# The first attention rewritten batch by batch, with the expert routing inside it and the routing's last small operations on GpSimd

**Profiler page.** How to read it: one execution, slowest core, us unless ns; L and a number is a source line. 1 busy time by engine, 2 the same in 40 slices (tenths; PEclk the granted TensorE clock), 3 DMA queues, 4 the chain that set the end, 5 groups by cost and what they waited for, 6 DMA issues and landing times. The chain is left out here.

```text
span 3196.4 us, 38289 instructions
## 1 busy us (share of the span) xinstructions
PE 2526.8 (79%) x14108; PEld 1708.2 (53%) x14125; DVE 1744.6 (55%) x3288; ACT 882.3 (28%) x1566; POOL 972.5 (30%) x542
## 2 busy tenths in 40 slices
PE   1856665543558999985699999999998866999998
PEld 1544443332555666662356666666665555566666
DVE  6499999997452222217356665665665435222221
ACT  0232222220351011101034444444443445101110
POOL 0156666664161111110323234233232016111111
PEclk6987788876759999997689999999999965999999
DMA  3000000000662233314755665566566054223331
GB/s 143 1 0 27 27 26 33 33 28 25 242 232 96 92 108 115 118 53 135 121 90 109 99 102 101 110 102 103 107 100 101 28 200 175 94 94 105 110 115 47
DMA packets 221389, 299.48 MB, mean 94 GB/s; under 512 B 20573, under 2 KB 195709, under 8 KB 218186
## 3 DMA queue, kind: packets, MB, share of 16 engines
q1 hardware_dynamic: 202122, 253.54, 32.2%
q0 software_dynamic: 12448, 32.64, 2.8%
q10 hardware_dynamic: 6688, 11.54, 1.0%
HBM read 197.09 MB, written 101.07 MB: 93 GB/s over the span
## 5 line engine op out<-in xcount | busy, mean ns | idle before, releaser
L1561 DVE TENSOR_REDUCE b_mneg<-b_p_s 128x1 f32<-128x512 f32 (+3 forms) x1024 | 416.8, 484 | 36.1 <-PE b_p_s L1735 36.1
L1433 ACT ACTIVATE b_pt<-b_p_t 128x512 f32<-128x512 f32 (+1 forms) x512 | 340.2, 703 | 290.4 <-PE b_p_t L1747 290.2
L1734 PE MATMUL b_p_s<-b_ks,b_qs 96*128 96x512 bf16 (+3 forms) x1024 | 242.5, 312 | 21.5 <-DMA b_ks<-parts 19.9
L1746 PE MATMUL b_p_t<-b_qs,b_ks 99*128 99x512 bf16 (+3 forms) x1024 | 233.3, 302 | 21.7 <-DVE b_xr L1523 13.9
L542 PE MATMUL a_p_c<-a_ident,a_grp 128*128 128x128 f32 x512 | 81.1, 314 | 214.2 <-DVE a_grp L440 214.2
L1079 PE MATMUL n_p_y<-n_w,n_hT 128*128 128x256 f32 x1024 | 225.0, 380 | 1.6 <-issue 1.0
L1079 PE MATMUL m_p_y<-m_w,m_hT 128*128 128x256 f32 x1024 | 225.0, 380 | 1.5 <-issue 0.8
L1070 PE MATMUL n_p_h<-n_xeT,n_w 128*128 128x512 f32 x512 | 224.3, 596 | 0.9 <-DVE n_xeT L964 0.9
L1070 PE MATMUL m_p_h<-m_xeT,m_w 128*128 128x512 f32 x512 | 224.0, 596 | 0.9 <-DVE m_xeT L964 0.9
L1079 PEld LDWEIGHTS n_p_y<-n_w,n_hT 128*128 128x128 f32 x1024 | 193.2, 190 | 30.9 <-issue 5.3
L1079 PEld LDWEIGHTS m_p_y<-m_w,m_hT 128*128 128x128 f32 x1024 | 193.2, 190 | 30.9 <-issue 5.3
(11 more groups left out here) (414 smaller groups left out, 4884.4 us busy)
## 6 DMA issues: line engine op xcount, KB each, us to landing
m_w<-in_L_ffn_w SPq DMA_DIRECT2D x32, 1024.0 KB, 8.6
n_w<-in_L_ffn_w SPq DMA_DIRECT2D x32, 1024.0 KB, 8.4
parts<-b_qp SPq DMA_DIRECT2D x16, 1536.0 KB, 6.1
b_qs<-parts SPq DMA_DIRECT2D x192, 128.0 KB, 4.6
b_ks<-parts SPq DMA_DIRECT2D x192, 128.0 KB, 7.4
rows<-m_ye ACTq DMA_DIRECT2D x16, 520.0 KB, 16.1
m_xe<-rows SPq DMA_DIRECT2D x16, 520.0 KB, 3.5
n_xe<-rows SPq DMA_DIRECT2D x16, 520.0 KB, 3.5
```

Of the source, the lines that this page charges most:

```text
L1433: nc.scalar.activation(pt[:, g, lo:hi], p_t[:, :, :].rearrange("p a n -> p (a n)")[:, lo:hi], ACT.Exp).then_inc(exp_ev, 1)
L1561: red = lambda i, src: V.tensor_reduce(to(i), src, AX.X, ALU.max, negate=True)
L1734: mm(p_s[:, m, lo:hi], query(i), keys(i), start=True, stop=False, skip_group_check=True)
L1746: mm(p_t[:, bank, lo:lo + SEQ - j * P], key(j), queries(j), start=True, stop=False, skip_group_check=True)
```

**Starting point.**

| what | value |
| --- | --- |
| time, median of three executions | 3196.31 us (3192.68 to 3197.04) |
| the profiled execution's own time | 3198.28 us |
| its span in the profile | 3196.4 us |
| mean granted TensorE clock | 0.881 |
| TensorE busy | 2526.8 us (79%) |
| VectorE busy | 1744.6 us (55%) |
| GpSimd busy | 972.5 us (30%) |
| ScalarE busy | 882.3 us (28%) |
| attention A and routing `m`, to the first read of the experts' tokens | 0 to 961.9 us |

**Reference program.**

```python
x = x + attn_a(layernorm(x))       # |i-j| <= 2, or i == 0, or j == 0
x = x + ffn(layernorm(x))          # below
x = x + attn_b(layernorm(x))       # causal, gated heads
x = x + ffn(layernorm(x))

# attn_a, 16 heads of 16 features
scores = einsum('bhid,bhjd->bhij', q, k) / 4
scores = where(local_mask | glob, scores, -1e9) + pos_bias
scores = where(scores < 0, -1e9, scores)
ctx = einsum('bhij,bhjd->bhid', softmax(scores), v)
return ctx @ wo.T + bo

# ffn
gate = softmax(xr @ Wg); idx = argmax(gate); gates_s = gate[idx]
loc = rank of the token among those of its expert;  valid = loc < 512
y = relu(x_of_expert @ w1[e]) @ w2[e]
return y * gates_s * valid
```

**Change tried.**

`stage_a` is replaced by a new one that works batch by batch with the features in the partitions and the 512 tokens in the free dimension. The products of queries with the five shifted keys are one instruction per half of the features, read from the accumulator of the projection; TensorE sums them by head with 0/1 matrices into a 128x448 tile of scores, and spreads the weights over the features again with other 0/1 matrices; VectorE multiplies them with the values, ScalarE those of token 0 and of the mean, and GpSimd adds the seven products up. The routing that stood in stage `m` is part of the same loop: the rows stay in on-chip memory, and each batch is normalised, routed and scattered in the loop. Parts of up to five and six batches are at work in one turn of the loop, which is unrolled. The routing's small operations behind the rank (capacity, address, gate, number) are on GpSimd. Behind a barrier follows `stage_experts`, the second half of `stage_moe`; its tokens and weights are loaded after the barrier. Attention B and stage `n` are as they were. The tables for both were adapted.

```diff
-def stage_a(nc, x, wq, bq, wk, bk, wv, bv, wo, bo, band_bias, first_bias, out):
...
+def stage_a(nc, x, wq, bq, wk, bk, wv, bv, wo, bo, tab, wg, tok, rows, out, taken, spare):
...
+        prod = sb("prod", [P, DC, OFF + 2, SEQ])
+        pv = sb("pv", [P, DC, OFF + 2, SEQ])
...
+            for e in range(EXPERTS):
+                sp.dma_start(rows_v[e], zero[:, :].unsqueeze(1).to_broadcast([P, ET, PAY])).then_inc(zeroed, 16)
...
+            def sums(b, c):
+                pool.wait_ge(pv_act, 4 * b + 2 * c + 2)
+                wait(pool, o_ps, 2 * b)
+                ch.then(pool.tensor_tensor(pv[:, c, 0:2, :], pv[:, c, 0:2, :], pv[:, c, 2:4, :], ALU.add))
+                ch.then(pool.tensor_tensor(pv[:, c, 0:2, :], pv[:, c, 0:2, :], pv[:, c, 4:6, :], ALU.add))
+                ch.then(pool.tensor_tensor(pv[:, c, 0, :], pv[:, c, 0, :], pv[:, c, 1, :], ALU.add))
+                pool.tensor_tensor(cT[:, c, :], pv[:, c, 0, :], pv[:, c, 6, :], ALU.add).then_inc(ctx_ok, 1)
+            def scatter(b):
+                best, rden, idx, place, valid, at, miss = routing(b)
+                num = toks[:, tile_of(b)]
+                pool.wait_ge(placed, b + 1)
+                ch.mark(pool.tensor_scalar(valid, place, float(CAP), None, ALU.is_lt))
+                ch.then(pool.tensor_scalar(at, idx, float(CAP), None, ALU.mult))
+                ch.then(pool.tensor_tensor(at, at, place, ALU.add))
+                ch.mark(pool.tensor_tensor(pay[:, tile_of(b), GATE], rden, valid, ALU.mult))
+                ch.mark(pool.tensor_copy(pay[:, tile_of(b), NUM], num))
+                ch.then(pool.tensor_scalar(miss, at, -float(N_TOK), None, ALU.add))
+                ch.then(pool.tensor_tensor(miss, miss, num, ALU.subtract))
+                ch.then(pool.tensor_tensor(at, miss, valid, ALU.mult))
+                ch.then(pool.tensor_scalar(at, at, float(N_TOK), None, ALU.add))
+                ch.then(pool.tensor_tensor(at, at, num, ALU.add))
+                pool.tensor_copy(slot[:, tile_of(b)], at).then_inc(routed, 1)
+                pool.wait_ge(routed, b + 1)
+                if b == 0:
+                    pool.wait_ge(zeroed, 16 * EXPERTS)
+                for t in range(BT * b, BT * b + BT):
+                    pool.indirect_dma_start(rows[:, :], bass.IndirectOffsetOnAxis(ap=slot[:, t:t + 1], axis=0), pay[:, t, :], None).then_inc(scattered, 16)
+            for s in range(NB + 5):
+                if live(s - 2):
+                    sums(s - 2, 1)
+                if live(s - 5):
+                    scatter(s - 5)
+                if live(s - 1):
+                    sums(s - 1, 0)
+            pool.wait_ge(scattered, 16 * TILES)
...
+            def first_keys(b, c):
+                wait(act, s_ps, b)
+                act.wait_ge(k_ok, 2 * b + 2)
+                act.wait_ge(q_ps, 2 * b + c + 1)
+                ch.mark(nc.scalar.copy(q0[:, c:c + 1], p_w[:, c, 0:1]))
+                A(prod[:, c, OFF, :], p_w[:, c, :], ACT.Copy, scale=kT[:, c, REACH:REACH + 1]).then_inc(first_ok, 1)
...
+            def broad(b, f):
+                c, u = phases[f]
+                act.wait_ge(pv_dve, 4 * b + f + 1)
+                act.wait_ge(v_ok, 2 * b + 2)
+                for s, scale in ((S_FIRST, vT[:, b % 2, c, REACH:REACH + 1]), (S_MEAN, vsum[:, b % 2, c:c + 1])):
+                    last = A(by_piece(pv[:, c, s, :])[:, :, u, :], p_b[:, :, s * PT:(s + 1) * PT], ACT.Copy, scale=scale)
+                last.then_inc(pv_act, 1)
...
+            for s in range(NB + 5):
+                if live(s - 3):
+                    deviation2(s - 3)
+                if live(s):
+                    keys(s, 1)
+                if live(s - 2):
+                    broad(s - 2, 3)
+                if live(s):
+                    keys(s, 0)
+                if live(s - 1):
+                    exponentials(s - 1)
+                    exponentials0(s - 1)
+                if live(s):
+                    values(s)
+                if live(s - 3):
+                    normalise2(s - 3)
+                if live(s - 4):
+                    gates(s - 4)
+                if live(s):
+                    first_keys(s, 0)
+                if live(s - 1):
+                    broad(s - 1, 0)
+                if live(s):
+                    first_keys(s, 1)
+                    first_queries(s)
+                if live(s + 1):
+                    normalise1(s + 1)
+                if live(s - 1):
+                    broad(s - 1, 1)
+                if live(s + 1):
+                    turned1(s + 1)
+                if live(s - 1):
+                    broad(s - 1, 2)
+                if live(s - 3):
+                    turned2(s - 3)
+                if live(s + 2):
+                    deviation1(s + 2)
...
+            def products(b, c):
+                dve.wait_ge(first_ok, 2 * b + c + 1)
+                wait(dve, s_ps, b)
+                V.tensor_tensor(prod[:, c, 0:OFF, :], p_w[:, c, :].unsqueeze(1).to_broadcast([P, OFF, SEQ]),
+                                window(kT[:, c, :], 0, [[1, OFF], [1, SEQ]]), ALU.mult).then_inc(prod_ok, 1)
+            def context(b, f):
+                c, u = phases[f]
+                dve.wait_ge(pb_ps, 4 * b + f + 1)
+                dve.wait_ge(v_ok, 2 * b + 2)
+                wait(dve, ctx_ok, 2 * (b - 1) + c + 1)
+                v = vT[:, b % 2, c, :]
+                V.tensor_tensor(pv[:, c, 0:OFF, :].rearrange("p o (j u t) -> p j u o t", u=2, t=PT)[:, :, u],
+                                p_b[:, :, 0:OFF * PT].rearrange("p j (o t) -> p j o t", t=PT),
+                                window(v, u * PT, [[2 * PT, JG], [1, OFF], [1, PT]]), ALU.mult)
+                V.scalar_tensor_tensor(junk[:, :, :], p_b[:, :, S_ROW * PT:], 1.0, window(v, REACH + u * PT, [[2 * PT, JG], [1, PT]]),
+                                       ALU.mult, ALU.mult, accum_out=r0[:, b % 2, c, u:u + 1]).then_inc(pv_dve, 1)
...
+            def scores(b):
+                dve.wait_ge(s_ps, b + 1)
+                ch.then(V.tensor_tensor(s7[:, :, :], p_s[:, 0:(OFF + 2) * PT].rearrange("p (o t) -> p o t", t=PT), band, ALU.add))
+                ch.mark(V.tensor_reduce(rw[:, 0:1], s7[:, OFF + 1, :], AX.X, ALU.max))
+                ch.then(V.tensor_reduce(one(mx), over(s7[:, 0:OFF + 1, :]), AX.X, ALU.max))
+                V.tensor_scalar(rp[:, :], piece_of, rw[:, 0:1], None, ALU.mult).then_inc(piece_ok, 1)
+                ch.mark(V.tensor_scalar(pT[:, S_MEAN, :], mx, 0.0, 1.0 / SEQ, ALU.is_lt, ALU.mult))
+                ch.then(V.tensor_scalar(den, mx, 0.0, None, ALU.max))
+                V.tensor_tensor(e6[:, :, :], s7[:, 0:OFF + 1, :], each(den), ALU.subtract).then_inc(e_in, 1)
+            def row_max(b):
+                dve.wait_ge(max_ps, b + 1)
+                ch.then(V.tensor_reduce(rw[:, 1:2], p_s[:, 0:PIECES], AX.X, ALU.max))
+                ch.mark(V.tensor_scalar(rw[:, 2:3], rw[:, 1:2], 0.0, 1.0 / SEQ, ALU.is_lt, ALU.mult))
+                V.tensor_scalar(rw[:, 3:4], rw[:, 1:2], 0.0, -1.0, ALU.max, ALU.mult).then_inc(m0_ok, 1)
+            def weights(b):
+                dve.wait_ge(e_out, b + 1)
+                ch.then(V.scalar_tensor_tensor(flat(e6), flat(s7[:, 0:OFF + 1, :]), 0.0, flat(e6), ALU.is_ge, ALU.mult))
+                ch.then(V.tensor_reduce(one(den), over(e6[:, :, :]), AX.X, ALU.add))
+                ch.then(V.scalar_tensor_tensor(den, pT[:, S_MEAN, :], float(SEQ), den, ALU.mult, ALU.add))
+                ch.then(V.reciprocal(den, den))
+                ch.mark(V.tensor_tensor(pT[:, 0:OFF + 1, :], e6[:, :, :], each(den), ALU.mult))
+            def row_parts(b):
+                dve.wait_ge(e0_out, b + 1)
+                V.scalar_tensor_tensor(e0[:, :], s7[:, OFF + 1, :], 0.0, e0[:, :], ALU.is_ge, ALU.mult, accum_out=rw[:, 4:5]).then_inc(part_ok, 1)
+            def row_weights(b):
+                dve.wait_ge(sum_ps, b + 1)
+                dve.wait_ge(part_ok, b + 1)
+                ch.then(V.scalar_tensor_tensor(rw[:, 5:6], rw[:, 2:3], float(SEQ), p_s[:, 0:1], ALU.mult, ALU.add))
+                ch.then(V.reciprocal(rw[:, 5:6], rw[:, 5:6]))
+                V.tensor_scalar(pT[:, S_ROW, :], e0[:, :], rw[:, 5:6], rw[:, 2:3], ALU.mult, ALU.add).then_inc(p_ok, 1)
...
+            def settle_places(b):
+                best, rden, idx, place, valid, at, miss = routing(b)
+                dve.wait_ge(ex_out, b + 1)
+                ch.then(V.tensor_reduce(one(rden), ex[:, :, :], AX.X, ALU.add))
+                ch.mark(V.reciprocal(rden, rden))
+                ch.then(V.tensor_reduce(one(seen[:, 1, :]), hot[:, :, :].rearrange("p t e -> p e t"), AX.X, ALU.add))
+                ch.then(V.tensor_tensor(seen[:, 0, :], seen[:, 0, :], seen[:, 1, :], ALU.add))
+                dve.wait_ge(cum_ps, b + 1)
+                V.tensor_copy(seen_b[:, :], seen[:, 0, :]).then_inc(seen_ok, 1)
+                ch.then(V.tensor_tensor(loc[:, :, :], by_tile(p_o[:, 0:BT * EXPERTS]), hot[:, :, :], ALU.mult))
```

(236 more changed lines are left out.)

869 lines of the change are left out of this document (414 added, 455 removed).

**Outcome.** New time over old: 0.8997, so faster.

The changed kernel takes 2875.55 us (median of four executions, 2872.21 to 2879.93) against 3196.68 us, a ratio of 0.8997 with a 95% interval of 0.8982 to 0.9013. That is 321 us less; 2890 us were forecast.

A forecast was written before the change was run, and what follows sets the result against it. VectorE was taken to bound the loop: sixteen batches of 34 us (545 us) plus 40, 50 and 20 make 655 in place of 962 us; with 2234 us untouched, 2889 us. Predicted 2890 us, range 2820 to 2985.

The forecast's parts named there:

- VectorE sets the pace, before and after: Attention A: VectorE busy 232.95 of 240 us before; in the new loop 27 to 30 us a batch, GpSimd below it.
- the prediction's count: New loop, work per batch: VectorE 27 to 30 us, GpSimd 26, ScalarE 20, TensorE 24 to 31.
- GpSimd holding VectorE before: Old attention A: the same 128x2048 product takes 6156 ns while GpSimd works on its own tiles, 2292 ns without.
- Little of the loss to GpSimd: New loop: large products read the accumulator and one tile only, so little loss to GpSimd expected; no size given.
- The turn of 34 us: One batch of the new loop: VectorE's 27 to 30 us of work plus 5 us of waits, 34 us.
- Its two rows: Profile rows for VectorE's cost: 512-element reduction 689 ns, small operation 172 ns; about 1 ns an element, 0.13 us an instruction.
- Start, end and barrier: Around the new loop: start 40 us, emptying of the pipeline 50, barrier and weights not loaded ahead 20.
- The way to slower: New loop: GpSimd holds VectorE as before and waits add up; 56 us a batch, 3240 us; slower had chance 0.04.

**Why the prediction held, and where it missed.**

**The main cause.** The change replaced the first attention and merged the routing into its loop, and the kernel went from 3196.7 to 2875.6 us. The rewritten attention by itself, with the old routing behind it, took 2916.4 us: 282 of the 321 us. The merging of the routing brought the remaining 24 to 41 us, by the two medians of the changed kernel. The 320 us in the two traces are 102 us at the start (first product at 32.1 instead of 133.8 us, since one batch and not all tokens is normalised and projected first), 106 us in the loop, 70 us of the last chunk's way out and token 0's queries that no longer stand alone, and 42 us between routing and pipeline end. The 106 us in the loop are mostly time in which GpSimd no longer holds VectorE: with seven eighths of GpSimd's work left out of both kernels the loops took 465 and 430 us, only 36 us apart, and about 37 us of the longer one were holds still left. VectorE's own work is about the same in both loops, some 405 us, but in the new one that includes the normalisation, token 0 and the routing.

**VectorE sets the pace, before and after: right.** It was busy for 232.95 of 240 us before, and is for 474.5 of 516 us of the new loop. With GpSimd's tiles narrowed in the old kernel VectorE's busy time fell by 163 us and the kernel's by 162. In the new loop the same narrowing made a turn 5.9 us shorter, with 4.8 us less of busy time, and leaving the routing out made it 4.0 us shorter, with 3.7 us less. TensorE isn't far behind, at 439 of the 516 us. By the prediction's count, for which it names no rows, TensorE has 24 to 31 us a turn and ScalarE 20; one full turn shows 29.4 and 18.5, and GpSimd 21.4 us where 26 were forecast.

**GpSimd holding VectorE before: right.** The prediction said that the same product takes 6.2 us beside GpSimd's work and 2.3 without it. With GpSimd's tiles narrowed to an eighth in the old kernel, 162 us went. It is the smaller part of the gain, though. The same narrowing in the changed kernel took 90 to 107 us off, so the change lowered the loss that the narrowing shows by some 55 to 72 us. With GpSimd narrowed in both, 3035.7 stands against 2785.9 us, and some 37 of these 250 us are holds that the narrowed old kernel still has. Counted with them, the change lowered the loss by some 90 to 110 us, and about 210 us of the gain have nothing to do with the holds.

**"Little of the loss to GpSimd" in the new loop: wrong.** The forecast, made because the large products read the accumulator and one tile only, held for the large products themselves: 1483 ns for 1280 elements, 2820 ns for 2560. It failed for the small instructions around them. A subtraction of 384 elements took 2584 ns where an instruction of the same form and size took 558, and a product of eight elements took 1766 ns, because each stood until GpSimd's running sum of 2.35 us had ended. With seven eighths of GpSimd's sums left out, VectorE's busy time fell by 4.8 us a turn and the turn from 34.4 to 28.5 us, or 94 us in the whole kernel. The prediction had no term for this. The Trainium skill, "SBUF — State Buffer", section "Who interferes with whom", says that the pair of ports which VectorE and GpSimd share is an exclusive lock for a whole instruction, taken by a VectorE instruction with two on-chip inputs or in a two-port mode. These traces agree in both kernels: with most of GpSimd's work left out, the 2584 ns became 580 in the changed kernel, and 6.2 us became 3.0 in the one before. So does the changed kernel with GpSimd's sums cut into quarters: same work, shorter instructions, 2844.3 us.

**The turn of 34 us: right, by errors that cancel.** Measured were 34.4 us. The prediction had 29 us of work and 5 us of waits between engines. Its two rows (689 ns for 512 elements, 172 ns for 8) give about 0.16 us on top for an instruction and not 0.13, so that its count comes to 29.6 us and not to 27.1. In the trace VectorE's busy time is 31.6 us, of which 4.8 are holds and 26.9 its own work, and 2.8 us are waits. The waits were mostly for TensorE's spreading of the weights. That the turn came out to within half a microsecond is luck.

**Start, end and barrier: a term too small.** Forecast were 40 us at the start, 50 for the emptying and 20 for the barrier and late weights. The first product came at 32.1 us. From the loop's last product (549.7 us) to the first read of tokens passed 92 us, and from there to the experts' first output 32.2 us instead of 27.8, as the weights are no longer loaded ahead and TensorE waits 4.7 us for them: 97 us in place of the 70 for the emptying and the barrier. The last 84.6 us show VectorE busy for only 46.3 us: in this stretch the last batches' residual, normalisation, logits, ranks and scatters follow one another, and TensorE's granted clock is 0.61 there against 0.93 in the loop, with few of its instructions to do. The loop, for which 545 us were forecast, ran 518 us from its first product to its last, as that is fifteen turns and not sixteen. By the traces 32 + 518 + 97 = 647 us so stand against 655: here too the errors cancel in part.

**The change's other part, the small operations on GpSimd: open.** Back on VectorE they are seven instructions of 0.15 to 0.74 us, and the kernel took 2888.3 us, between the two medians of the changed kernel itself (2875.6 and 2892.7 us). Their effect is at most a few tenths of a per cent, and these runs don't show its sign.

**The way to slower** supposed that the holds would go on as before, and the waits add up, to a turn of 56 us. The holds did go on, but not on the large products, at 4.8 us a turn, and the waits came to 2.8 us.

**What to carry to other kernels.**

List the pacing engine's instructions by shape and look for two of one form with different times: the gap can be a hold by the other engine, and it counts as busy time, so no list of waits shows it. Where GpSimd has long tile operations beside a busy VectorE, a VectorE instruction that needs the shared access costs the rest of the running GpSimd instruction however small it is; read one operand from the accumulator, or cut GpSimd's instructions into shorter ones (here 31 to 48 us for the cut alone). When a loop is bound by one engine, look at once at what stands in front of it and behind it: here two thirds of the gain were there (214 of 320 us).

**What the runs showed of the hardware.**

- The hold is by whole instruction and works both ways. In the old kernel, VectorE's 2.3 us and GpSimd's 3.7 us alternate, and both engines show about 5.9 us for each. GpSimd's own rows are therefore too long as well: a product of 2048 elements shows 5.87 us, of which only 3.7 are its own.
- An instruction of one on-chip input and as few as four elements is held too (`TENSOR_SCALAR`, 1073 ns against 170 ns with GpSimd's sums narrowed). Reductions of 128x2048 (2288 ns as the mean of 40, in the old kernel) and products with one input from the accumulator (2815 to 2825 ns) never were.
- TensorE's products of 32 rows overlap: from 100 to 500 us of the changed kernel 352 of them (32x512), 681 ns each on average, fill 53.7 us, which is 0.61 us for four.
- The changed kernel's executions ranged from 2872 to 2902 us, and the longer ones had the lower mean granted TensorE clock (0.928 down to 0.917); which of the two causes the other isn't shown.
